# Two states at a time in the product with C of a Mamba scan, on one Trainium2 core

## The chip, the cores and the metric

The kernel runs on one core of a Trainium2 chip. Its engines are TensorE (PE in the profile), VectorE (DVE), ScalarE (ACT), GpSimd (POOL) and SyncE (SP), which here issues every DMA. They run side by side and are ordered by semaphores alone. The metric is the device time of one execution in microseconds (us); the median of several runs counts.

## What is computed

The input is x of 16 sequences of 256 tokens of 128 numbers. A modulated layer norm leads into a bidirectional Mamba block (each direction is a convolution over time, a selective scan with 16 states and a gate); its output is scaled and added to x. A second modulated norm leads into a mixture of eight experts, of which each token uses two. The scan of one direction, which is where this case happens:

```python
def step(h, ins):
    d_t, B_t, C_t, u_t = ins
    dA = jnp.exp(d_t[:, :, None] * A)
    h = h * dA + (d_t * u_t)[:, :, None] * B_t[:, None, :]
    y_t = jnp.einsum('bdn,bn->bd', h, C_t)
    return (h, y_t)
...
y = y + u * Dp
y = y * jax.nn.silu(z)
return jnp.einsum('bld,od->blo', y, outW)
```

## The kernel before, in words

The batch is cut into eight chunks of two sequences (512 tokens). Channels lie on partitions, in two halves of 128, so that one state of one direction is a tile of 128 x 1024. A chunk has 32 steps, one for each state of each direction: steps 0 to 15 for the forward direction, 16 to 31 for the backward one. A step t is made of:

- ScalarE's decay, `step` (L824): exp(delta x A) for the state, two activations into PSUM, in a ring of two buffers, so it waits for scan t-2.
- GpSimd's drive, `drive_step` (L1425): du x B, in a ring of four, so it waits for scan t-4.
- VectorE's scan, `scan` (L1094): h along time, into `state`, a ring of two (`SB`). It waits for decay, drive and for product t-2.
- VectorE's product with C, `times_c` (L1107, in the last half chunk L1103), called `hc` in the rows: state x C, into a ring of four. VectorE's order is scan t, then product t-1.
- TensorE's sum, `nsum` (L455): eight transposing matmuls add the product to y in `yT` (PSUM). Before the first of a direction `skip_sum` (L447) starts y with u x D.
- SP's loads of the rows of B and C for later steps (L331, L341), each spread over all partitions.

Everything else is a "piece" that is hung into this row of steps. Tables at the head of the file say behind which step each engine does which piece: `PE_SIDE`, `ACT_SIDE`, `DVE_PRE`, `DVE_SIDE`, `POOL_SIDE` and `SP_SIDE`, and for the last chunk `PE_LAST` and so on. On TensorE a piece's name is followed by the PSUM bank that it fills, and it waits until the bank's former use has been emptied. In an iteration i the pieces of three chunks meet: the backward direction of chunk i and the forward one of chunk i+1 are prepared (conv, u, z, xd, dt, sp..., de, du), and chunk i-1 is finished (yb, y, out, att, res, xn2, ln2T, mod2, router, routeA, routeB, hid, raw, gelu, eo, comb, finish). uF0 is the forward direction's silu of the first half of the channels; spFexp, spFadd and spFln are its softplus, deF0 and deF1 the transposes of the result and their copies to `delta`; duF is delta x u on GpSimd; gateB and gateF multiply y by silu(z) (L1116) into `gT`, from which yb transposes back. hid0a is half of the hidden layer of expert 0, raw or gelu its way to SBUF, eo0 the expert's output and comb0 its weighted sum on VectorE (L1172). Routing is routeA and routeB (L1136 to L1156). Iterations 2 to 6 are one hardware loop on each engine; 0, 1 and 7 are written out.

`BESIDE` is a table of rules for the drives. With b the entry of a step, the drive of step t waits until product t-b-2 is done, so that it starts beside a scan:

```python
beside = int(BESIDE.get(NS * d + n, "0"))
if beside and head > RING:
    pool.wait_ge(hc_done, t - beside - 1)
```

In the end of the program the last chunk is finished in halves of one sequence, with the same pieces by other names (tgate, tyb, tout, tatt, tres, th, te).

## Time and profile before

| | before |
|---|---|
| runs | 1256.47 us median of 3 (1256.3 to 1256.59) |
| profiled execution, its own time | 1255.68 us |
| its span on the core | 1253.9 us |
| VectorE busy | 1099.3 us, 88% |
| TensorE busy | 932.9 us, 74% |
| ScalarE busy | 887.3 us, 71% |
| GpSimd busy | 742.3 us, 59% |

The rows further down come from one profiled execution. Busy time of GpSimd and VectorE holds time in which an instruction had been started and was held by the other engine. In a list in order of time a row has its start, its length, engine, line, operation and tiles, a count, and in brackets the idle time ahead of it with what ended it. In a row of a group the busy total, the mean in ns, and the idle time ahead with its causes stand between the bars.

### The profile page before, as it was taken

What the parts mean: (1) busy time and instruction counts of PE and PEld (TensorE: products, weight loads), DVE (VectorE), ACT (ScalarE), POOL (GpSimd) and SP (SyncE); (2) the same over time, 40 slices, a digit from 0 to 9 for tenths busy, and PEclk for the clock granted to TensorE, in tenths of its full rate; (3) what the DMA queues carried; (4) which work ended last, traced back from release to release, by engine and by line L of the source; (5) the groups of instructions that cost most, each with busy time, mean ns of one, the idle gap of its engine ahead of it and who ended that gap; (6) DMA issues with size and microseconds to landing.
All of it is one profiled execution on the core that took longest, in us unless ns stands there. A gap on an engine that the chain in (4) does not pass through costs nothing.

```text
span 1253.9 us, 16974 instructions
## 1 busy us (share of the span) xinstructions
PE 932.9 (74%) x5128; PEld 691.3 (55%) x5128; DVE 1099.3 (88%) x1185; ACT 887.3 (71%) x1319; POOL 742.3 (59%) x360
## 2 busy tenths in 40 slices
PE   6666657687868868668676887768776787766778
PEld 4465545555556555546445664555555566455557
DVE  1799999989988979999799997999979999999874
ACT  6675658868686876958678586876858688685653
POOL 0667577465866577555584557746576466756440
PEclk9777779899979999889898998889988899987889
DMA  4344334243353433433444342624325233434300
GB/s 172 126 119 134 119 131 137 91 134 112 111 167 108 124 111 127 118 116 112 110 136 115 104 135 84 164 87 131 117 91 169 92 114 118 141 112 125 102 26 9
DMA packets 82541, 145.75 MB, mean 116 GB/s; under 512 B 8880, under 2 KB 17328, under 8 KB 82352
## 3 DMA queue, kind: packets, MB, share of 16 engines
q1 hardware_dynamic: 82480, 145.08, 37.8%
q8 instruction: 21, 0.34, 0.1%
q14 instruction: 40, 0.33, 0.1%
HBM read 141.90 MB, written 3.15 MB: 116 GB/s over the span
## 4 chain that ended last, share of the span: by engine, by line
PE 26%; DVE 21%; issue 20%; ACT 14%; POOL 2%; DMA 1%; DVEq 1%; ACTq 0%; POOLq 0%; SPq 0%
DVE hc L1107 8%; PE yT L455 7%; DVE state L1094 6%; ACT decay L824 5%; PE bank L553 5%; PE bank L559 4%; DVE acc L1172 3%; PE bank L404 2%; ACT L824 2%; PE bank L437 2%; DMA x_in<-x_l 1%; PE bank L419 1%; DVE hc L1103 1%; PE bank L412 1%; DVE pick L1154 1%
## 5 line engine op out<-in xcount | busy, mean ns | idle before, releaser
L1425 POOL TENSOR_TENSOR drive<-du,b_sb 128x1024 f32<-128x1024 f32 x240 | 603.2, 2528 | 417.3 <-DVE hc L1107 384.5
L1094 DVE TENSOR_TENSOR_SCAN state<-decay,drive 128x1024 f32<-128x1024 f32 x256 | 585.7, 2288 | 56.0 <-issue 15.1
L824 ACT ACTIVATE decay<-delta,amat 128x510 f32<-128x510 f32 x480 | 309.9, 680 | 165.0 <-DVE state L1094 164.1
L1107 DVE TENSOR_TENSOR hc<-state,c_sb 128x1024 f32<-128x1024 f32 x240 | 337.3, 1405 | 1.8 <-PE yT L455 1.1
L455 PE MATMUL yT<-wt,hc 128*128 128x128 f32 x1920 | 276.8, 303 | 69.8 <-DVE hc L1107 69.6
L455 PEld LDWEIGHTS yT<-wt,hc 128*128 128x128 f32 x1920 | 251.6, 159 | 113.8 <-DVE hc L1107 80.1
L553 PE MATMUL bank<-h2T,wt 128*128 128x512 f32 x222 | 124.4, 668 | 91.1 <-DVE acc L1170 35.9
L404 PE MATMUL bank<-hT,wconv 128*128 128x512 f32 x256 | 123.7, 633 | 0.7 <-issue 0.7
L559 PE MATMUL bank<-wt,g 128*128 128x128 f32 x880 | 108.4, 277 | 17.8 <-ACT g L879 12.8
L559 PEld LDWEIGHTS bank<-wt,g 128*128 128x128 f32 x880 | 102.3, 192 | 27.8 <-ACT g L879 20.3
L553 PEld LDWEIGHTS bank<-h2T,wt 128*128 128x128 f32 x222 | 38.3, 205 | 125.2 <-DVE acc L1170 41.7
L824 ACT ACT_TABLE_LOAD x76 | 97.5, 1283 | 1.3
L404 PEld LDWEIGHTS bank<-hT,wconv 128*128 128x128 f32 x256 | 50.8, 207 | 57.6 <-issue 57.2
L1172 DVE SCALAR_TENSOR_TENSOR acc<-bank,wexp,acc 128x128 f32<-128x128 f32 x192 | 53.8, 341 | 24.8 <-PE bank L559 23.9
L1420 POOL TENSOR_TENSOR drive<-du,b_sb 128x1024 f32<-128x1024 f32 x16 | 39.4, 2480 | 29.7 <-DVE hc L1103 24.9
L869 ACT COPY g<-bank 128x512 f32<-128x512 f32 x55 | 32.1, 583 | 32.9 <-PE bank L553 32.4
L527 PE MATMUL bank<-wt,gT 128*128 128x128 f32 x120 | 21.3, 304 | 36.5 <-DVE gT L1116 18.0
L1406 POOL TENSOR_TENSOR du<-delta,u 128x1024 f32<-128x1024 f32 x15 | 43.3, 2888 | 6.2 <-ACT delta L788 6.2
L527 PEld LDWEIGHTS bank<-wt,gT 128*128 128x128 f32 x120 | 13.8, 151 | 55.7 <-ACT u L753 24.7
L393 PE MATMUL bank<-wt,xn 128*128 128x128 f32 x60 | 13.3, 363 | 36.7 <-ACT szT L759 36.6
L412 PE MATMUL bank<-wt,hT 128*128 128x256 f32 x128 | 33.5, 392 | 8.6 <-ACT u L753 8.6
L426 PE MATMUL bank<-dtwb,xdbl 9*128 9x256 f32 x128 | 34.7, 401 | 3.6 <-ACT xdbl L776 3.6
(217 smaller groups left out, 1215.3 us busy)
## 6 DMA issues: line engine op xcount, KB each, us to landing
b_sb<-bc_rows SPq DMA_DIRECT2D x256, 256.0 KB, 3.4
c_sb<-bc_rows SPq DMA_DIRECT2D x256, 256.0 KB, 3.5
wt<-wpack SPq DMA_DIRECT2D x1, 2304.0 KB, 10.3
x_in<-x_l SPq DMA_DIRECT2D x8, 256.0 KB, 4.9
x<-x_l SPq DMA_DIRECT2D x7, 256.0 KB, 2.7
out_l<-acc SPq DMA_DIRECT2D x7, 256.0 KB, 6.2
bc_rows<-xdbl SPq DMA_DIRECT2D x16, 64.0 KB, 3.2
wt<-wpack SPq DMA_DIRECT2D x1, 966.0 KB, 5.3
```

What stands on the lines that cost most here:

```text
L404: last = nc.tensor.matmul(dst, wconv[:, d, j, k * P:(k + 1) * P], hT[:, :, at:at + SEQ], start=(j == 0), stop=(j == TAPS - 1))
L412: last = nc.tensor.matmul(dst[:, h * DI:(h + 1) * DI], hT[:, b, at:at + P], inw[:, d, DI:2 * DI], start=True, stop=True)
L455: last = nc.tensor.matmul(yT[:, s, k * P:(k + 1) * P], hc[:, n % HB, k, s * P:(s + 1) * P], ident, start=False, stop=(n == NS - 1 and k == ...
L553: nc.tensor.matmul(dst, w1[:, e, k * P:(k + 1) * P], h2T[:], start=True, stop=True).then_inc(h_full, 1)
L559: mm = nc.tensor.matmul(dst[:, s * DM:(s + 1) * DM], g[:, e % GB, k, s * P:(s + 1) * P], w2[:, e, k, :], start=(k == 0), stop=(k == KF - 1))
L824: nc.scalar.activation(seqs(decay, r)[:, k, :, here], delta[:, d, k, :].rearrange("p (b t) -> p b t", b=CB)[:, :, here], ACT.Exp, scale=am ...
L1094: nc.vector.tensor_tensor_scan(state[:, n % SB, :][:, rng], decay[:, n % DRING, :][:, rng], drive[:, r, :][:, rng], 0.0, ALU.mult, ALU.add ...
L1107: nc.vector.tensor_tensor(hc[:, n % HB].rearrange("p k (b t) -> p k b t", b=CB), seqs(state, n % SB), c_sb[:, n % CRING, :].rearrange("p ( ...
L1172: nc.vector.scalar_tensor_tensor(out=acc[:, s, :], in0=part, scalar=wexp[:, s, e:e + 1], in1=acc[:, s, :], op0=ALU.mult, op1=ALU.add).then ...
L1406: nc.gpsimd.tensor_tensor(du[:, d], delta[:, d], u[:, d], ALU.mult).then_inc(du_done, 1)
L1420: nc.gpsimd.tensor_tensor(pairs(drive, r), du[:, d, :, b * SEQ:(b + 1) * SEQ].unsqueeze(1) .to_broadcast([P, 2, ND, SEQ]), b_sb[:, r, :].r ...
L1425: nc.gpsimd.tensor_tensor(seqs(drive, r), du[:, d].rearrange("p k (b t) -> p k b t", b=CB), b_sb[:, r, :].rearrange("p (b t) -> p b t", b= ...
```

## The change

Products with C are made for two states in one instruction of 128 x 2048, behind every second scan; `state` becomes a ring of four. TensorE adds both behind that. The gate is written over `szT`, so `gT` goes; `xn2` shares `xn` and `att` shares `h2T`, with waits for their readers (in the last chunk `att` and the accumulator lie in `du` instead). The tables of pieces, the drives' rules and the loads' places are new. Further hunks only rename tiles or put `du`, `xn` or `szT` in place of the tiles that went.

```diff
-SB = 2
+SB = 4
...
-PE_SIDE = {0: "convB0/0 ybB0/0 convB1/1 ybB1/1", 1: "out/0 xdB/1 attT/0 dtB0/1", 3: "dtB1/1 zB0/0", 5: "zB1/1 gr0/1 ln2T/0", 7: "ln1T/1", 8: "hid0a/1", 9: "router/0 hid0b/0 deB0/1 deB1/0 hid1a/1 gr1/1", 11: "eo0/0 hid1b/1 hid2a/0", 14: "eo1/0", 15: "gr2/0", 16: "hid2b/1 gr3/1 ybF0/0 ybF1/0 convF0/1 convF1/0 zF0/1 zF1/0", 17: "xdF/1", 20: "hid3a/0 hid3b/1", 21: "dtF0/1 dtF1/0", 23: "eo2/1", 24: "eo3/0 hid4a/1 hid4b/0 hid5a/1", 25: "hid5b/0", 26: "eo4/1", 27: "eo5/0 deF0/1 deF1/0 hid6a/1 hid6b/0 hid7a/1 hid7b/0 eo6/1 eo7/0"}
-ACT_SIDE = {3: "uB0", 4: "yB0 uB1", 5: "yB1", 6: "att xdB dtB0", 7: "dtB1 spBexp", 8: "xn2", 9: "zB0 zB1 gr0 xn1", 10: "mod2", 11: "spBadd mod1", 12: "raw0a spBln uDB raw0b", 13: "deB0", 14: "gapexp deB1 gelu0 gr1 gelu1a", 15: "gelu1b", 16: "raw2a gr2", 19: "gr3 yF0 raw2b yF1", 21: "uF0 uF1 zF0 zF1", 23: "xdF gelu2 gelu3a gelu3b", 24: "dtF0", 25: "dtF1 spFexp spFadd", 27: "raw4a raw4b gelu4 gelu5a gelu5b", 29: "spFln uDF", 31: "deF0 deF1 raw6a raw6b gelu6 gelu7a gelu7b"}
+PE_SIDE = {0: "convB0/1 ybB0/0 convB1/1 ybB1/0", 2: "out/0 xdB/1 attT/0 dtB0/1", 3: "dtB1/1", 4: "zB0/0", 7: "zB1/1 gr0/1 ln2T/0", 8: "ln1T/1", 9: "hid0a/1 router/1 hid0b/0 deB0/1 deB1/0 gr1/1 hid1a/1", 10: "hid1b/1 eo0/0", 12: "gr2/1 eo1/1 hid2a/0", 16: "hid2b/1 gr3/1 ybF0/0 ybF1/0 convF0/1 convF1/0 zF0/1 zF1/0", 18: "xdF/0", 20: "hid3a/0 hid3b/1", 22: "dtF0/1 dtF1/0", 23: "eo2/1 eo3/0 hid4a/1 hid4b/0 hid5a/1 hid5b/0", 24: "eo4/1", 26: "eo5/0 deF0/1 deF1/0 hid6a/1 hid6b/0 hid7a/1 hid7b/0 eo6/1 eo7/0"}
+ACT_SIDE = {3: "uB0 yB0", 4: "uB1 yB1", 6: "att xdB dtB0", 7: "dtB1", 8: "xn2 spBexp", 9: "zB0 zB1 xn1", 10: "mod2", 11: "gr0 mod1", 12: "raw0a spBadd spBln uDB raw0b", 13: "gapexp deB0", 14: "deB1 gr1 gelu0 gelu1a", 16: "gelu1b", 18: "raw2a raw2b", 19: "gr2 yF0 yF1", 20: "gr3", 21: "uF0 uF1 zF0 zF1", 23: "xdF gelu2 gelu3a gelu3b", 24: "dtF0", 25: "dtF1 spFexp spFadd", 27: "raw4a raw4b gelu4 gelu5a gelu5b", 28: "uDF spFln", 30: "deF0 deF1 raw6a raw6b gelu6 gelu7a gelu7b"}
-DVE_SIDE = {5: "ln1 res", 11: "routeA", 12: "routeB", 14: "comb0", 16: "comb1", 24: "comb2", 25: "comb3", 27: "comb4", 28: "comb5", 31: "comb6 comb7"}
-POOL_SIDE = {5: "finish", 9: "root", 15: "duB", 31: "duF"}
-BESIDE = {0: "3", 2: "2", 3: "3", 4: "2", 5: "2", 6: "2", 7: "3", 8: "2", 9: "3", 10: "3", 11: "3", 12: "3", 13: "3", 14: "2", 15: "2", 16: "2", 17: "1", 18: "2", 19: "2", 20: "2", 21: "2", 22: "3", 23: "1", 24: "1", 25: "1", 26: "2", 27: "2", 28: "1", 29: "2", 30: "3", 31: "1"}
-SP_SIDE = {7: "x1", 8: "x_in", 9: "store", 13: "rowsB", 27: "rowsF"}
-PE_LAST = {0: "convB0/0 ybB0/0 convB1/1 ybB1/1", 1: "out/0 xdB/1 attT/0 dtB0/1", 3: "dtB1/1 zB0/0", 5: "zB1/1 ln2T/0", 8: "hid0a/1", 9: "router/0 hid0b/0 deB0/1 deB1/0 hid1a/1", 11: "eo0/0 hid1b/1 hid2a/0", 14: "hid2b/0 eo1/1", 16: "ybF0/1 ybF1/1", 19: "hid3a/1 hid3b/0 eo2/1", 20: "eo3/0", 21: "hid4a/1", 22: "hid4b/0 hid5a/1 hid5b/0", 24: "eo4/1 tyb0/0", 25: "eo5/y0", 26: "tout0/0", 27: "tatT0/y0 hid6a/1", 28: "hid6b/y0 hid7a/1 tln0/y0", 29: "hid7b/0", 30: "eo6/1", 31: "trt0/y0 eo7/0 th00/1"}
-ACT_LAST = {3: "uB0", 4: "yB0 uB1", 5: "yB1", 6: "att xdB dtB0", 7: "dtB1 spBexp", 8: "xn2", 9: "zB0 zB1", 10: "mod2", 11: "uDB spBadd", 12: "spBln raw0a gapexp raw0b", 13: "deB0", 14: "deB1 gelu0 gelu1a gelu1b", 15: "raw2a", 18: "raw2b yF0 yF1", 21: "gelu2 gelu3a gelu3b", 25: "raw4a raw4b", 26: "gelu4 gelu5a gelu5b", 27: "ty0", 28: "tatt0", 29: "raw6a", 30: "raw6b txn0", 31: "gelu6 gelu7a gelu7b tmod0"}
+DVE_SIDE = {5: "ln1 res", 11: "routeA", 13: "routeB", 15: "comb0", 16: "comb1", 24: "comb2", 25: "comb3", 27: "comb4", 28: "comb5", 31: "comb6 comb7"}
+POOL_SIDE = {4: "finish", 9: "root", 15: "routed duB", 30: "duF"}
+BESIDE = {0: "3", 1: "3", 3: "3", 4: "3", 5: "2", 6: "3", 7: "3", 10: "2", 11: "3", 12: "3", 15: "3", 16: "3", 17: "2", 18: "3", 19: "2", 20: "1", 21: "3", 22: "1", 23: "3", 24: "1", 25: "3", 26: "2", 27: "3", 31: "2"}
+SP_SIDE = {2: "x_in", 6: "x1", 9: "store", 11: "rowsB", 24: "rowsF"}
+PE_LAST = {0: "convB0/1 ybB0/0 convB1/1 ybB1/0", 2: "out/0 xdB/1 attT/0 dtB0/1", 3: "dtB1/1", 4: "zB0/0", 7: "zB1/1 ln2T/0", 9: "hid0a/1 router/1 hid0b/0 deB0/1 deB1/0 hid1a/1", 10: "hid1b/1 eo0/0", 12: "eo1/1 hid2a/0", 16: "hid2b/1 ybF0/0 ybF1/1", 18: "hid3a/1 hid3b/0", 20: "eo2/1 eo3/0", 21: "hid4a/1 hid4b/0", 22: "hid5a/1 hid5b/0", 24: "tyb0/y0", 25: "tout0/y0 eo4/1 eo5/0", 26: "tatT0/y0", 27: "hid6a/1 hid6b/0", 28: "hid7a/1 hid7b/0", 29: "tln0/y0", 30: "eo6/1 eo7/0 trt0/y0", 31: "th00/1"}
+ACT_LAST = {3: "uB0 yB0", 4: "uB1 yB1", 6: "att xdB dtB0", 7: "dtB1", 8: "xn2 spBexp", 9: "zB0 zB1", 10: "mod2", 12: "raw0a spBadd spBln uDB raw0b", 13: "gapexp deB0", 14: "deB1 gelu0 gelu1a", 16: "gelu1b", 17: "raw2a raw2b", 18: "yF0 yF1", 21: "gelu2 gelu3a gelu3b", 25: "raw4a raw4b", 26: "gelu4 gelu5a gelu5b", 27: "ty0", 28: "tatt0", 29: "raw6a raw6b", 31: "txn0 tmod0 gelu6 gelu7a gelu7b"}
-DVE_LAST = {5: "res", 11: "routeA routeB", 13: "comb0", 16: "comb1", 23: "comb2 comb3", 27: "comb4 comb5", 28: "tres0", 31: "tra0 comb6 comb7"}
-POOL_LAST = {5: "finish", 9: "root", 14: "duB", 30: "troot0"}
+DVE_LAST = {5: "res", 11: "routeA", 13: "routeB", 15: "comb0", 16: "comb1", 22: "comb2 comb3", 27: "comb4 comb5", 28: "tres0", 31: "comb6 comb7 tra0"}
+POOL_LAST = {4: "finish", 9: "root", 15: "routed duB", 31: "troot0"}
...
+ACT_ORDER = [piece for step in sorted(ACT_SIDE) for piece in ACT_SIDE[step].split()]
+XN2_FIRST = ACT_ORDER.index("xn2") < ACT_ORDER.index("xn1")
...
-        gT = sb("gT", [P, TT, DI])
-        xn2 = sb("xn2", [P, TT, DM])
-        att = sb("att", [P, CT])
+        att = h2T
...
+        bank.update(spare)
-        acc_t = xn
-        bank.update(spare)
+        att_t, acc_t = du[:, 0, 0], du[:, 0, 1].rearrange("p (s d) -> p s d", s=TT)
...
-            def y_back(dst, q, k):
+            def y_back(dst, q, d, k):
-                    last = nc.tensor.transpose(dst[:, s * P:(s + 1) * P], gT[:, s, k * P:(k + 1) * P], ident)
+                    last = nc.tensor.transpose(dst[:, s * P:(s + 1) * P], szT[:, d, s, k * P:(k + 1) * P], ident)
...
                 q0 = 2 * i
                 for s in range(NSTEP):
                     t = NSTEP * i + s
-                    if s > 0:
-                        if s % NS == 1:
-                            skip_sum(q0 + s // NS, first=(first and s == 1))
-                        if last and s > NS:
-                            nsum_pair(t - 1, s - 1 - NS)
-                        else:
-                            nsum(t - 1, q0 + (s - 1) // NS, (s - 1) % NS)
-                    elif not first:
-                        nsum(t - 1, q0 - 1, NS - 1)
+                    if s % NS == 1:
+                        skip_sum(q0 + s // NS, first=(first and s == 1))
+                    if s % 2 == 0 and not (first and s == 0):
+                        for n in (s - 2, s - 1):
+                            if last and n >= NS:
+                                nsum_pair(NSTEP * i + n, n - NS)
+                            else:
+                                nsum(NSTEP * i + n, q0 + n // NS, n % NS)
                     for piece in (PE_LAST if last else PE_SIDE).get(s, "").split():
                         use, of = piece.split("/")
                         if use not in skip:
...
-            nsum_pair(NSTEP * NCH - 1, NS - 1)
+            for m in (NS - 2, NS - 1):
+                nsum_pair(NSTEP * LC + NS + m, m)
...
+                    seen = c - 1 if XN2_FIRST else c - 2
+                    if not (isinstance(c, int) and seen <= 0):
+                        act.wait_ge(ln2_full, seen)
...
             def silu_z(src, q, d, b):
                 act.wait_ge(z_full, CB * q + b + 1)
                 if not (isinstance(q, int) and q < 2):
-                    act.wait_ge(gate_done, q - 1)
+                    act.wait_ge(yb_full, ND * (q - 1))
                 nc.scalar.activation(szT[:, d, 2 * b:2 * b + 2, :], src.rearrange("p (h e) -> p h e", h=2),
                                      ACT.Silu).then_inc(sz_done, 1)
 
...
                 act.wait_ge(out_full, c + 1)
                 if not first_chunk(c):
                     act.wait_ge(attT_full, c)
+                    act.wait_ge(h_full, NE * KF * c)
+                    act.wait_ge(router_full, c)
                 for b in range(CB):
                     nc.scalar.activation(att[:, b * SEQ:(b + 1) * SEQ], src[:, b * SEQ:(b + 1) * SEQ], ACT.Identity,
                                          scale=mods[:, 2, bass.ds(CB * c + b, 1)]).then_inc(att_done, 1)
...
                 act.wait_ge(root_s, ROOT * (c + 3))
                 if not first_chunk(c):
                     act.wait_ge(ln2_full, c)
+                if isinstance(c, int) and c >= NCH - 2:
+                    act.wait_ge(ln1_full, NCH)
+                else:
+                    act.wait_ge(ln1_full, c + 2 if XN2_FIRST else c + 3)
                 for s in range(TT):
-                    nc.scalar.activation(xn2[:, s, :], x1[:, s, :], ACT.Identity, scale=rstd[:, 1, s:s + 1],
+                    nc.scalar.activation(xn[:, s, :], x1[:, s, :], ACT.Identity, scale=rstd[:, 1, s:s + 1],
                                          bias=shift[:, 1, s:s + 1]).then_inc(xn2_done, 1)
 
             def modulate2(src, c):
                 act.wait_ge(ln2_full, c + 1)
-                if not first_chunk(c):
-                    act.wait_ge(h_full, NE * KF * c)
+                act.wait_ge(attT_full, c + 1)
                 for b in range(CB):
                     nc.scalar.activation(h2T[:, b * SEQ:(b + 1) * SEQ], src[:, b * SEQ:(b + 1) * SEQ], ACT.Identity,
                                          scale=mods[:, 4, bass.ds(CB * c + b, 1)],
...
                                              drive[:, r, :][:, rng], 0.0, ALU.mult, ALU.add).then_inc(scan_done, 1)
 
             def times_c(t, q, n, head):
-                dve.wait_ge(scan_done, t + 1)
-                dve.wait_ge(c_loaded[n % CRING], 16 * (NS // CRING * q + n // CRING + 1))
+                dve.wait_ge(scan_done, t + 2)
+                for m in (n, n + 1):
+                    dve.wait_ge(c_loaded[m % CRING], 16 * (NS // CRING * q + m // CRING + 1))
                 if head >= HB:
-                    dve.wait_ge(summed, t - HB + 1)
+                    dve.wait_ge(summed, t + 2 - HB)
                 if first_chunk(q - 2 * LC - 1):
-                    nc.vector.tensor_tensor(hc[:, n % HB].rearrange("p j (k t) -> p j k t", k=ND), pairs(state, n % SB),
-                                            c_sb[:, n % CRING, :].rearrange("p (j t) -> p j t", j=2).unsqueeze(2)
-                                            .to_broadcast([P, 2, ND, SEQ]), ALU.mult).then_inc(hc_done, 1)
+                    nc.vector.tensor_tensor(hc[:, n % HB:n % HB + 2].rearrange("p m j (k t) -> p (m j) k t", k=ND),
+                                            state[:, n % SB:n % SB + 2, :].rearrange("p m (j k t) -> p (m j) k t", j=2, k=ND),
+                                            c_sb[:, n % CRING:n % CRING + 2, :].rearrange("p m (j t) -> p (m j) t", j=2)
+                                            .unsqueeze(2).to_broadcast([P, 4, ND, SEQ]), ALU.mult).then_inc(hc_done, 2)
                     return
-                nc.vector.tensor_tensor(hc[:, n % HB].rearrange("p k (b t) -> p k b t", b=CB), seqs(state, n % SB),
-                                        c_sb[:, n % CRING, :].rearrange("p (b t) -> p b t", b=CB).unsqueeze(1)
-                                        .to_broadcast([P, ND, CB, SEQ]), ALU.mult).then_inc(hc_done, 1)
+                nc.vector.tensor_tensor(hc[:, n % HB:n % HB + 2],
+                                        state[:, n % SB:n % SB + 2, :].rearrange("p j (k c) -> p j k c", k=ND),
+                                        c_sb[:, n % CRING:n % CRING + 2, :].unsqueeze(2).to_broadcast([P, 2, ND, CT]),
+                                        ALU.mult).then_inc(hc_done, 2)
 
             def gate_y(q, d):
                 dve.wait_ge(summed, NS * (q + 1))
                 dve.wait_ge(sz_done, CB * (q + 1))
-                if not (isinstance(q, int) and q == 0):
-                    dve.wait_ge(yb_full, ND * q)
-                nc.vector.tensor_tensor(gT[:], yT[:], szT[:, d], ALU.mult).then_inc(gate_done, 1)
+                nc.vector.tensor_tensor(szT[:, d], yT[:], szT[:, d], ALU.mult).then_inc(gate_done, 1)
 
             def residual(src, c):
                 dve.wait_ge(attT_full, c + 1)
...
-                    if s > 0:
-                        if s % NS == 1:
-                            skip_sum(q0 + s // NS, first=(first and s == 1))
-                        if last and s > NS:
-                            nsum_pair(t - 1, s - 1 - NS)
-                        else:
-                            nsum(t - 1, q0 + (s - 1) // NS, (s - 1) % NS)
-                    elif not first:
-                        nsum(t - 1, q0 - 1, NS - 1)
+                    if s % NS == 1:
+                        skip_sum(q0 + s // NS, first=(first and s == 1))
+                    if s % 2 == 0 and not (first and s == 0):
+                        for n in (s - 2, s - 1):
+                            if last and n >= NS:
+                                nsum_pair(NSTEP * i + n, n - NS)
+                            else:
+                                nsum(NSTEP * i + n, q0 + n // NS, n % NS)
```

## Rows read from the trace of the kernel before

**Rows 1.** The page: span, busy time, and three of its groups

```profile
span 1253.9 us, 16974 instructions
...
PE 932.9 (74%) x5128; PEld 691.3 (55%) x5128; DVE 1099.3 (88%) x1185; ACT 887.3 (71%) x1319; POOL 742.3 (59%) x360
...
L824 ACT ACTIVATE decay<-delta,amat 128x510 f32<-128x510 f32 x480 | 309.9, 680 | 165.0 <-DVE state L1094 164.1
...
L824 ACT ACT_TABLE_LOAD x76 | 97.5, 1283 | 1.3
...
b_sb<-bc_rows SPq DMA_DIRECT2D x256, 256.0 KB, 3.4
```

**Rows 2.** VectorE by line and form: busy us, mean ns, idle ahead and its causes

```profile
L1094 DVE TENSOR_TENSOR_SCAN state<-decay,drive 128x1024 f32<-128x1024 f32 x256 | 585.7, 2288 | 56.0 <-issue 15.1 <-ACT decay L824 14.3 <-POOL drive L1425 4.9
L1107 DVE TENSOR_TENSOR hc<-state,c_sb 128x1024 f32<-128x1024 f32 x240 | 337.3, 1405 | 1.8 <-PE yT L455 1.1
L1172 DVE SCALAR_TENSOR_TENSOR acc<-bank,wexp,acc 128x128 f32<-128x128 f32 x192 | 53.8, 341 | 24.8 <-PE bank L559 23.9
...
L1154 DVE TENSOR_TENSOR pick<-pick 128x32 f32<-128x32 f32 x7 | 11.5, 1646 | 0.0
...
L1336 DVE TENSOR_TENSOR du<-delta,u 128x512 f32<-128x512 f32 x2 | 1.4, 692 | 23.6 <-ACT delta L788 23.6
...
L1156 DVE TENSOR_TENSOR wexp<-pick,gate 128x32 f32<-128x32 f32 x7 | 1.3, 192 | 0.2
```

**Rows 3.** VectorE in order of time, chunk 4

```profile
623.52 1.20 DVE L1116 TENSOR_TENSOR gT<-yT,szT 128x1024 f32<-128x1024 f32 x1
624.64 1.22 DVE L1107 TENSOR_TENSOR hc<-state,c_sb 128x1024 f32<-128x1024 f32 x1
625.96 2.29 DVE L1094 TENSOR_TENSOR_SCAN state<-decay,drive 128x1024 f32<-128x1024 f32 x1
...
629.53 2.29 DVE L1094 TENSOR_TENSOR_SCAN state<-decay,drive 128x1024 f32<-128x1024 f32 x1
...
680.48 2.29 DVE L1094 TENSOR_TENSOR_SCAN state<-decay,drive 128x1024 f32<-128x1024 f32 x1
682.69 1.20 DVE L1107 TENSOR_TENSOR hc<-state,c_sb 128x1024 f32<-128x1024 f32 x1
683.99 2.29 DVE L1094 TENSOR_TENSOR_SCAN state<-decay,drive 128x1024 f32<-128x1024 f32 x1
...
694.11 1.21 DVE L1107 TENSOR_TENSOR hc<-state,c_sb 128x1024 f32<-128x1024 f32 x1
```

**Rows 4.** GpSimd in order of time, from 691 us

```profile
691.88 7.97 POOL L1425 TENSOR_TENSOR drive<-du,b_sb 128x1024 f32<-128x1024 f32 x3 [5.51 <-DVE hc L1107]
```

**Rows 5.** Chunk 4 in stretches: length; PE, PEld, DVE, ACT, POOL busy; clock, DMA share, GB/s

```profile
617.80:647.10 29.30, 23.06 (x87) 12.83 (x88) 27.85 (x36) 17.61 (x25) 19.10 (x9) 0.88 0.44 138
647.10:708.60 61.50, 42.63 (x235) 33.69 (x234) 57.77 (x61) 45.16 (x69) 34.88 (x19) 0.86 0.40 109
708.60:733.40 24.80, 21.67 (x134) 16.26 (x133) 22.86 (x18) 21.96 (x30) 15.22 (x7) 1.00 0.35 111
733.40:768.00 34.60, 26.01 (x176) 20.10 (x174) 27.96 (x35) 26.40 (x37) 23.24 (x9) 1.00 0.38 124
sum 150.20, PE 113.37 PEld 82.89 DVE 136.43 ACT 111.13 POOL 92.45; mean PE 28.34 PEld 20.72 DVE 34.11 ACT 27.78 POOL 23.11
```

**Rows 6.** TensorE behind the jump; below, its busy time, granted clock, DMA share, GB/s

```profile
621.27 1.97 PE L455 MATMUL yT<-wt,hc 128*128 128x128 f32 x8 [5.30 <-DVE hc L1107]
...
621.00:624.00 3.00, 2.73 (x10) 0.50 0.33 106
```

**Rows 7.** ScalarE in order of time, end of chunk 3

```profile
602.41 1.05 ACT L788 COPY delta<-bank 128x512 f32<-128x512 f32 x2
...
610.36 1.30 ACT L824 ACTIVATE decay<-delta,amat 128x510 f32<-128x510 f32 x2
```

**Rows 8.** VectorE in order of time, the loop's jump

```profile
617.80 2.29 DVE L1094 TENSOR_TENSOR_SCAN state<-decay,drive 128x1024 f32<-128x1024 f32 x1 [3.73 <-issue]
```

21 lines of the change are left out of this document (10 added, 11 removed).

## The prediction

> **What bounds the kernel now.** The page comes first [rows 1]: VectorE is busy for 88% of the span, GpSimd for 59%, and GpSimd's time holds waits. The groups by form [rows 2] say with what: 256 scans of 2.29 us and 256 products with C of 1.4 us (240 in the row, 16 more in the last half chunk) are 945 of VectorE's 1099 us. Then VectorE's order of time [rows 3]. A step without a drive beside its product goes from scan to scan in 3.51 us (680.48 to 683.99): 2.21 us from the scan's start to the product's, 1.30 from there to the next scan, though the product lasts 1.20. That scan waits on the product just in front of it (two states in the ring). Where nothing waits on the instruction in front, as at the gate, the next one starts 0.08 us before the end (1.20 long, 1.12 to the next). With a drive beside the scan the step is 3.57 us (625.96 to 629.53).
>
> GpSimd's order [rows 4] shows why drives have rules. A drive takes 2.35 us, next to a scan it costs nothing, but a product and a drive exclude each other: three drives that were free to run took 7.97 us, of which 3 x 2.35 are 7.05, since a product of 1.21 us had come between them; and the products' mean of 1405 ns against 1200 undisturbed is 49 us over the 240. The routing's sum over 32 elements took 1.65 us on average, its neighbour of the same size 0.19 [rows 2], for the same reason. The Trainium skill says of this (SBUF — State Buffer, Who interferes with whom) that a VectorE instruction with two SBUF inputs and a GpSimd one that reads SBUF block each other for their whole length; the rows agree, the scan with one input in PSUM being free of it.
>
> The work repeats in chunks; I cut chunk 4, of 150.2 us, into four stretches [rows 5]: steps 0 to 5, steps 6 to 19, steps 20 to 25, and the rest up to the next chunk's scan 0. The share of VectorE is 95, 94, 92 and 81%. ScalarE's is 60 and 73% in the first two, but 89% and 76% in the last two, where it is idle only at the very end, behind its last decays. So VectorE bounds the first two thirds and ScalarE is nearly level in the last third: a saving on VectorE is not worth the same everywhere.
>
> **The products.** Per two steps, VectorE spends 2 x 3.51 = 7.02 us now. After: two scans that start 2.20 apart, with no wait on the instruction in front (four states), so 4.40; and one product of 2048 elements. No row has one. Bounds: 512 elements take 0.69 us [rows 2] and 1024 take 1.20, so another 1024 at that slope (0.51 per 512) gives 2.22 us; the other end is two products, 2.40. I take 2.22, less the 0.08 overlap: 2.14. Sum 6.54, a saving of 0.48 us a pair; with 2.40 and the gaps kept it would be 7.02 - 2 x 2.21 - 2.50 = 0.10. The range runs from 0.10 to 0.48, so 13 to 61 us over 128 pairs. The Trainium skill (VectorE: DVE Perf Modes, The TRN2 errata) has (N+151)/0.96 ns for such an instruction, by which the pair takes 2.29 us, and (The DRAIN you can't avoid) that a semaphore between VectorE instructions costs nothing. By the two together the saving is about 0.16 us a pair, an estimate of 20 us in all; the 1.30 against 1.12 us of rows 3 speaks against the second.
>
> **The drives.** Behind a pair, two drives start: 0.03 + 2 x 2.35 = 4.73 us, where two scans last 4.40. A single drive overhangs its scan by 2.38 - 2.20 = 0.18 and cost the product 0.06 [rows 3], so 0.12 of a drive's end does no harm; two overhang by 0.33 and cost about 0.2. Net of the old 2 x 0.06 that is 0.1 us a pair, 1 us a chunk. Without a rule (steps 2, 8, 9, 13, 14, 28 to 30) a drive may meet a pair: then a pair is held by up to 2.3 us, but one that already waits goes first, as rows 4 show. "routed" keeps du off the routing's small operations; there the sum's 1.65 us should fall to 0.2, and others like it: some 3 us a chunk.
>
> **The stretches of one chunk**, with scan 0's start as zero and each engine's order followed with the durations above. Steps 0 to 5, now 29.3 us. The pair (30,31) ends at 4.4, 1.0 later than product 31 now, and the gate needs both states' sums on TensorE. Those of one state, eight matmuls, take 1.97 us there, at a granted clock of 0.50, its lower level (1.2 GHz), behind 5.3 us of idle [rows 6]. Now the gate just hides them behind scan 1; for two states 3.9 us of them end at 8.4, and the gate, due at 6.6, waits 1.8. The convolutions, the out-projection and the residual follow. The new bank order (yB0 behind uB0, yB1 behind uB1) lets each transpose of y go right behind its convolution, which gives back most: I get 29.8, with one product of 1.3 still owed.
>
> Steps 6 to 19, now 61.5: 14 scans (30.8), seven pairs (15.0), the gate, two combines and the routing (6.0) are 51.8 us. To that come waits: about 2 for decay 10 behind ScalarE's xn, z and table loads, 1.0 for a routing operation behind drive 14, 1.5 for pairs that meet a drive, 0.7 for decay 15: 57.0. Gone are comb1's wait and the routing's stalls. The owed product is paid here. Steps 20 to 25, now 24.8: ScalarE sets the pace. Decays 22 and 24 stand behind silu and gelu, and the copy xdF behind sums that wait for both z fills on TensorE: 25.7.
>
> Steps 26 to 31 and the loop's jump, now 34.6. deF0 to gelu7b now stand behind decay 31; after, ahead of it. From the first delta copy to the end of the next decay are 602.41 to 611.66, 9.25 us [rows 7]. From scan 25's end ScalarE has decay 27 (1.36), raw4a to gelu5b with a table load (to 6.0), load and decay 28 (8.7), uDF and the Ln between two loads (13.6), decays 29 and 30 (16.3); the copies start there and decay 31 is ready at about 25.3. VectorE has comb3, scan 26, a pair, scan 27, comb4, scan 28, a pair, comb5 (14.2), waits 0.7 for decay 29, then scans 29 and 30 and a pair: 21.5. Scan 31 is held 3.8 us. duF, one step earlier, and drive 31 behind it end at 24.1, below that. In return the last combines find their experts done (the combines' waits for TensorE are 23.9 us in all, 3.4 a chunk [rows 2]), and the wait of 3.73 at the loop's jump stays [rows 8]. 33.3, and one product less done.
>
> Sum: +0.5 - 4.5 + 0.9 - 1.3 = -4.4 us, with the owed products cancelling over the period. Six chunks (1 to 6): -26.4. Chunk 0 has no pieces of a chunk before and is nearly scans and products: 16 x 0.48 less 1 and less the late du, -5. Chunk 7 has the halved pieces: -4.4, and +1 for a second sum ahead of its last gate. Sum -34.8. Walks miss small hold-ups; I keep 32. The profiled execution is 1255.7 us (span 1253.9), 0.8 below the median: 1256.5 - 32 = 1224.
>
> **What costs nothing.** The gate written over szT: same size, and its input from PSUM keeps it clear of the drives as now; szT's next z is six steps behind the transposes. Shared xn: xn1 waits for ln2T, which stands between the z copies on TensorE; about 1 us on ScalarE, counted in the wait for decay 10. att in h2T and its waits: the last hidden product lies six steps back. Loads: x_in goes out at step 2 in place of 8 and x1 at 6, behind the earlier finish, both well ahead of step 5's norms. rowsF at step 24 makes SP wait for xdF with b rows 25 and c rows 22 queued behind; they go out about 6 us ahead of their drive. If that cover went, a late row would hold a drive by its 3.4 us of landing [rows 1], once a chunk, 27 us.
>
> **Rivals.** (A) VectorE's saving shows nearly whole, because the waits I count fall together with ones that are there now: 128 x 0.48 - 8 of drives = 53 us, 1203. For it: 88% busy; against it: 89% of ScalarE in stretch 3. 15%. (B) The lock sets the pace: two drives and a pair exclude each other, 4.73 + 2.22 = 6.95 us against 7.14 now with two drives. That is 0.19 a pair, 24 us, and the losses of the last stretches (scan 31 held 3.8 less 2.5, xdF 1.3, seven times: 18) stand against it: 1250. Against it as a pace: a chunk has 32 x 2.35 + 16 x 2.22 = 111 us of such work in 145. 12%. (C) The gap of 0.1 us behind a product stays though nothing waits on it, and scans follow one another no closer than 2.3 us: only 2 x 1.20 - 2.22 = 0.18 is saved a pair, 23 us; with 18 of losses 1251. This is where the Trainium skill's VectorE: DVE Perf Modes (The DRAIN you can't avoid) would have it. 5%, as rows 3 show 1.12 behind the gate. (D) Slower: decay 31 behind deF0 to gelu7b. If the deltas' copies are 5 us later than I have them, scan 31 is held for the whole 9 us in place of 3.8: 7 x 5.2 = 36 on top of the forecast, 1260, and from 4.6 us of extra lateness the change is slower than before. For it: the copies wait for sums that wait for comb5 and the Ln, with no slack, and duF and drive 31 hang on the same copies. Against it: ScalarE's queue up to there holds nothing that it doesn't hold now. 13%. That the change doesn't do what it says (the drives' rules stay without effect, as most are met already) is within B.
>
> **Numbers.** The forecast, with 55%, spans 1208 to 1240. The range takes in A's end and most of B and C: 1202 to 1255; left out are D and a little below. By 0.2% (2.5 us, about what a measurement of this kernel can tell from no change): faster in the forecast, A and most of B and C, 83%; within 5%; slower 12%.
>
> **What would show it.** 128 products of 2.2 to 2.3 us, scans 2.20 apart behind one another, and VectorE busy near 1050 us. A wait of the gate for yT's sums near 1.8 us once a chunk. Scan 31 waiting for a decay, 3 to 4 us, seven times, while the waits of the last combines vanish. pick near 0.2 us. Chunks of about 146 us; stretch two should have gained most. Wrong if the pair takes 2.4 or more, if pairs are held by drives for over 1 us on average, or if scan 31 is held 8.

## The result, and the profile after

The changed kernel takes 1221.76 us (median of four runs, 1219.86 to 1224.79) against 1256.38 us for the kernel before beside it (1254.94 to 1256.59): a ratio of 0.9729, interval 0.9705 to 0.9753, so 34.6 us or 2.7% faster. Forecast were 1224 us and a range of 1202 to 1255. The profiled execution took 1223.07 us, with a span of 1221.3. The total fits within 3 us, but in part by luck, for misses in several places cancel; the rest of this text is about that.

The page's span, busy line, drives and instruction queue, against [rows 1]:

```profile
span 1221.3 us, 16818 instructions
...
PE 949.6 (78%) x5128; PEld 705.3 (58%) x5128; DVE 1048.1 (86%) x1057; ACT 889.4 (73%) x1321; POOL 752.5 (62%) x360
...
q14 instruction: 20, 0.16, 0.0%
```

VectorE works 51 us less, and 128 of its instructions have gone. The products make up 22.4 of the 51 us: they were busy for 337.3 + 22.2 and are now for 316.8 + 20.3. Three small operations of the routing (gap, gate and the sum pick, L1136, L1147 and L1154 before) make up 23.5 more, from 29.9 to 6.4, as the forecast had it from "routed", which keeps du off them. But it isn't "routed" alone: in the kernel further down with the drives' rules of before, which has it too, pick takes 2.23 us. The last line is a queue that carries instructions, with packets and MB behind its name; the kernel before has this one:

```profile
q14 instruction: 40, 0.33, 0.1%
```

VectorE by line and form, against [rows 2]:

```profile
L1102 DVE TENSOR_TENSOR_SCAN state<-decay,drive 128x1024 f32<-128x1024 f32 x256 | 581.5, 2279 | 84.9 <-ACT decay L827 57.7 <-ACT decay L816 16.8 <-POOL drive L1434 6.0
L1117 DVE TENSOR_TENSOR hc<-state,c_sb 128x2048 f32<-128x2048 f32 x120 | 316.8, 2640 | 0.7 <-DMA c_sb<-bc_rows 0.5 <-DVE state L1102 0.2
L1181 DVE SCALAR_TENSOR_TENSOR acc<-bank,wexp,acc 128x128 f32<-128x128 f32 x196 | 54.6, 340 | 8.1 <-PE bank L559 7.5
...
L1163 DVE TENSOR_TENSOR pick<-pick 128x32 f32<-128x32 f32 x7 | 1.3, 192 | 0.0
```

A pair of products takes 2.64 us on average, pick 0.19. The scans now wait for ScalarE's decays for 57.7 + 16.8 us, where it was 14.3, and the combines' wait for TensorE fell from 23.9 to 7.5. The gate waits 11.9 us for TensorE, where it waited for nothing, and the residual 7.2, where it was 1.5. The 15.1 us of "issue" have gone.

VectorE in order of time around the second jump of the loop, where chunk 4 begins, against [rows 3] and [rows 8]:

```profile
596.46 2.29 DVE L1102 TENSOR_TENSOR_SCAN state<-decay,drive 128x1024 f32<-128x1024 f32 x1 [3.36 <-ACT decay L816]
598.67 2.26 DVE L1181 SCALAR_TENSOR_TENSOR acc<-bank,wexp,acc 128x128 f32<-128x128 f32 x8
600.85 2.28 DVE L1102 TENSOR_TENSOR_SCAN state<-decay,drive 128x1024 f32<-128x1024 f32 x1
603.04 2.27 DVE L1117 TENSOR_TENSOR hc<-state,c_sb 128x2048 f32<-128x2048 f32 x1
605.23 2.28 DVE L1102 TENSOR_TENSOR_SCAN state<-decay,drive 128x1024 f32<-128x1024 f32 x1
609.16 1.22 DVE L1125 TENSOR_TENSOR szT<-yT,szT 128x1024 f32<-128x1024 f32 x1 [1.66 <-PE yT L455]
...
634.01 4.46 DVE L1102 TENSOR_TENSOR_SCAN state<-decay,drive 128x1024 f32<-128x1024 f32 x2
638.39 2.27 DVE L1117 TENSOR_TENSOR hc<-state,c_sb 128x2048 f32<-128x2048 f32 x1
640.58 2.28 DVE L1102 TENSOR_TENSOR_SCAN state<-decay,drive 128x1024 f32<-128x1024 f32 x1
...
646.09 2.29 DVE L1102 TENSOR_TENSOR_SCAN state<-decay,drive 128x1024 f32<-128x1024 f32 x1 [3.23 <-ACT decay L827]
648.29 3.94 DVE L1117 TENSOR_TENSOR hc<-state,c_sb 128x2048 f32<-128x2048 f32 x1
```

From the scans at 634.01 to the one at 640.58 are 6.57 us for two steps, against 7.02: 0.45 saved. The gate waits 1.66 us, scan 31 waits 3.36, scan 10 waits 3.23, and the pair behind it is held by a drive (3.94 in place of 2.27). And scan 0 starts at 600.85 with no wait at all: the 3.73 us at the jump [rows 8] are not there.

Chunk 4 in the same four stretches as [rows 5]:

```profile
600.85:629.62 28.77, 22.49 (x85) 13.27 (x85) 24.72 (x33) 16.53 (x24) 20.24 (x10) 0.88 0.46 140
629.62:688.20 58.58, 44.88 (x240) 34.79 (x241) 55.11 (x53) 45.91 (x71) 36.27 (x18) 0.83 0.38 112
688.20:713.60 25.40, 24.05 (x124) 16.96 (x122) 21.14 (x15) 22.12 (x30) 15.34 (x8) 0.93 0.41 129
713.60:743.60 30.00, 25.84 (x182) 20.78 (x182) 25.84 (x30) 26.58 (x37) 22.56 (x9) 1.00 0.46 125
```

Forecast were 29.8, 57.0, 25.7 and 33.3 us: 145.8 against 142.75. The 3.73 us at the jump, forecast to stay, are more than that difference of 3.0. By chunks, from one scan 0 to the next (the last row is from chunk 7's scan 0 to the end of the span):

| chunk | before, us | after, us | difference | forecast |
|---|---|---|---|---|
| 0 | 132.5 | 130.7 | -1.8 | -5 |
| 1 | 146.35 | 144.42 | -1.9 | -4.4 |
| 2 | 147.7 | 143.27 | -4.4 | -4.4 |
| 3 | 150.19 | 141.5 | -8.7 | -4.4 |
| 4 | 150.1 | 142.75 | -7.35 | -4.4 |
| 5 | 150.44 | 142.11 | -8.3 | -4.4 |
| 6 | 146.28 | 141.56 | -4.7 | -4.4 |
| 7 and the end | 189.3 | 194.0 | +4.7 | -3.4 |

Chunks 2 to 5 end with one of the four jumps. Without the jumps' 3.78, 3.73, 3.64 and 3.93 us of before, chunks 3 to 5 gained 5.0, 3.7 and 4.4 us and chunk 6 gained 4.7, near the 4.4 worked out, and chunk 2 only 0.6. So the jumps gave 15.1 us that were not forecast, chunks 0 to 2 gave 9.5 less than forecast, and the end lost 4.7 where 3.4 were to be won, 8.1 more. These misses nearly cancel, 15.1 against 17.6, so that the total comes near the forecast says little for the single steps.

### The profile page after: what moved, and what is told of

Same layout as the page of the kernel before. It is cut to its first block and busy times, and to the rows that moved or that the text cites. A ratio compares the mean times of both kernels' runs of the same rounds, so it can differ in the third digit from the quotient of the medians.

```text
span 1221.3 us, 16818 instructions
## 1 busy us (share of the span) xinstructions
PE 949.6 (78%) x5128; PEld 705.3 (58%) x5128; DVE 1048.1 (86%) x1057; ACT 889.4 (73%) x1321; POOL 752.5 (62%) x360
## 5 line engine op out<-in xcount | busy, mean ns | idle before, releaser
L1434 POOL TENSOR_TENSOR drive<-du,b_sb 128x1024 f32<-128x1024 f32 x240 | 616.9, 2597 | 319.7 <-DVE hc L1117 282.2
L1102 DVE TENSOR_TENSOR_SCAN state<-decay,drive 128x1024 f32<-128x1024 f32 x256 | 581.5, 2279 | 84.9 <-ACT decay L827 57.7
L455 PE MATMUL yT<-wt,hc 128*128 128x128 f32 x1920 | 265.6, 299 | 72.9 <-DVE hc L1117 72.8
L1117 DVE TENSOR_TENSOR hc<-state,c_sb 128x2048 f32<-128x2048 f32 x120 | 316.8, 2640 | 0.7 <-DMA c_sb<-bc_rows 0.5
L455 PEld LDWEIGHTS yT<-wt,hc 128*128 128x128 f32 x1920 | 244.7, 156 | 104.6 <-DVE hc L1117 77.7
L404 PE MATMUL bank<-hT,wconv 128*128 128x512 f32 x256 | 129.1, 656 | 13.3 <-ACT u L756 10.9
L559 PE MATMUL bank<-wt,g 128*128 128x128 f32 x896 | 116.7, 289 | 24.2 <-ACT g L887 19.9
L559 PEld LDWEIGHTS bank<-wt,g 128*128 128x128 f32 x896 | 111.3, 203 | 38.1 <-ACT g L887 27.8
L1415 POOL TENSOR_TENSOR du<-delta,u 128x1024 f32<-128x1024 f32 x15 | 35.3, 2355 | 53.9 <-ACT delta L791 48.9
L1429 POOL TENSOR_TENSOR drive<-du,b_sb 128x1024 f32<-128x1024 f32 x16 | 41.3, 2601 | 26.8 <-DVE hc L1112 24.3
L756 ACT ACTIVATE u<-bank,wt 128x512 f32<-128x512 f32 x32 | 21.7, 687 | 30.3 <-PE bank L404 30.1
L823 ACT ACTIVATE decay<-delta,amat 128x255 f32<-128x255 f32 x64 | 26.5, 464 | 13.5 <-DVE state L1102 13.5
L437 PE MATMUL bank<-wt,sp_r 128*128 128x128 f32 x128 | 24.2, 322 | 15.6 <-ACT sp L799 8.0
```

The lines of the kernel that those rows point to most:

```text
L404: last = nc.tensor.matmul(dst, wconv[:, d, j, k * P:(k + 1) * P], hT[:, :, at:at + SEQ], start=(j == 0), stop=(j == TAPS - 1))
L455: last = nc.tensor.matmul(yT[:, s, k * P:(k + 1) * P], hc[:, n % HB, k, s * P:(s + 1) * P], ident, start=False, stop=(n == NS - 1 and k == ...
L559: mm = nc.tensor.matmul(dst[:, s * DM:(s + 1) * DM], g[:, e % GB, k, s * P:(s + 1) * P], w2[:, e, k, :], start=(k == 0), stop=(k == KF - 1))
L1102: nc.vector.tensor_tensor_scan(state[:, n % SB, :][:, rng], decay[:, n % DRING, :][:, rng], drive[:, r, :][:, rng], 0.0, ALU.mult, ALU.add ...
L1117: nc.vector.tensor_tensor(hc[:, n % HB:n % HB + 2], state[:, n % SB:n % SB + 2, :].rearrange("p j (k c) -> p j k c", k=ND), c_sb[:, n % CR ...
L1415: nc.gpsimd.tensor_tensor(du[:, d], delta[:, d], u[:, d], ALU.mult).then_inc(du_done, 1)
```

## The experiments

Theory 1 of the expectations is the prediction's account, with the jump and the end as the table above shows them. Every ratio is against the kernel before on the same chip; with after beside it, its 1221.76 us stand against 1256.38.

**Single products with the new tables, with four states and with two.** The product of one state comes back behind every scan, in VectorE's and TensorE's order; all other things are those of after.

```diff
-                    if s % 2 == 0 and not (first and s == 0):
-                        times_c(t - 2, 2 * i + (s - 2) // NS, (s - 2) % NS, s - 2 if first else HB)
+                    if not (first and s == 0):
+                        times_c(t - 1, 2 * i + (s - 1) // NS, (s - 1) % NS, s - 1 if first else HB)
```

The second one also has `SB = 2`.

> The changed kernel with its tables, the gate in place and the ring of four states, but a product of 128x1024 behind every scan again, with TensorE's sums one state at a time. Theory 1 (the ring, which takes the wait on the instruction in front away, carries the gain, and the double length only a little): in the changed kernel a pair of steps without stalls goes 2.20 + 2.19 + 2.18 = 6.57 us; with single products and no wait it would be 2 x (2.20 + 1.12) = 6.64 us, 0.07 more, 9 us over 128 pairs at most, and the gate would no longer wait 1.2 to 1.7 us for two sums in each chunk, which gives back up to 12 us: 1212 to 1231 us. Theory 2 (the double length carries it, 0.4 us a pair): 1255 us or more.

Measured: 1241.73 us, ratio 0.9892 (0.9867 to 0.9916).

> As single4, with the ring of two states of the kernel before, so that each scan waits on the product just in front of it. Theory 1: the step goes back from 3.32 to 3.51 us where nothing stalls, 0.19 x 256 = 49 us on VectorE, of which the stretches that ScalarE paces swallow a third: 30 to 45 us above single4. Theory 2: within 5 us of single4.

Measured: 1288.21 us, ratio 1.0247 (1.023 to 1.0264). The two products with C, four states first, then two:

```profile
L1115 DVE TENSOR_TENSOR hc<-state,c_sb 128x1024 f32<-128x1024 f32 x240 | 369.4, 1539 | 14.0 <-PE yT L455 11.7 <-issue 1.4 <-DVE state L1102 0.8
```

```profile
L1115 DVE TENSOR_TENSOR hc<-state,c_sb 128x1024 f32<-128x1024 f32 x240 | 418.9, 1746 | 9.5 <-PE yT L455 8.7 <-DMA c_sb<-bc_rows 0.8
```

The ring alone is worth 46.5 us here, a little over the 30 to 45 that were expected. But the expectation had it all from the wait on the product in front, and the rows show a second part that it left out: the products are busy 49.5 us less, held for a shorter time by drives. How the 46.5 us divide is not shown. With two states the new tables make single products slower than the kernel before (ratio 1.0247).

The pair is worth another 20 us, which was not expected: four states and single products should have come near after. The mean says where. An undisturbed product takes 1.20 us, so 240 of 1.539 are held for 81 us; 120 pairs of 2.640, undisturbed 2.27, for 44. The pair saves 37 us of holding and, with its own 2.27 against 2 x 1.20, 16 more; the product's wait of 11.7 us for TensorE goes too. Against that the scans wait for decays and drives for 81 us in after and 53 here, and after's gate waits 11.9 us and its residual 7.2 for TensorE, where here neither waits over 0.1. The balance of these, some 18 us, is near the 20 measured. Why the pairs are held less is my reading and was not tested by itself: two scans in a row leave room for nearly two drives; one scan between two products leaves room for one that already overhangs.

**The ring with the old tables.** All tables of pieces, the rules and the loads as before, and single products, but the ring of four and the gate in place. Against the kernel before, the edit comes to this, beside the tiles that were renamed or shared to make room, with the waits for their readers:

```diff
-SB = 2
+SB = 4
...
-                nc.vector.tensor_tensor(gT[:], yT[:], szT[:, d], ALU.mult).then_inc(gate_done, 1)
+                nc.vector.tensor_tensor(szT[:, d], yT[:], szT[:, d], ALU.mult).then_inc(gate_done, 1)
```

> The kernel before with one thing of the change: the ring of four states (and the gate written over szT, xn and h2T shared, which make the room). Single products, all tables of before. Theory 1 (the wait on the product just in front is worth 0.19 us a step, and the old tables were no hindrance to it): 0.19 x 256 = 49 us of VectorE's time less what ScalarE's stretches swallow, 1215 to 1232 us. Rival (the ring is worth little without the new tables): over 1245 us.

Measured: 1238.45 us, ratio 0.9858 (0.9837 to 0.988). A step takes 3.32 us, and the jump's wait is still there:

```profile
612.11 2.29 DVE L1102 TENSOR_TENSOR_SCAN state<-decay,drive 128x1024 f32<-128x1024 f32 x1 [3.92 <-issue]
614.32 1.20 DVE L1115 TENSOR_TENSOR hc<-state,c_sb 128x1024 f32<-128x1024 f32 x1
615.43 2.28 DVE L1102 TENSOR_TENSOR_SCAN state<-decay,drive 128x1024 f32<-128x1024 f32 x1
```

From the scan to the next are 3.32 us, not 3.51 [rows 3], so the 0.19 us behind each product were the wait on it. The whole is 17 us faster than before, between the two theories' ranges: 49 us on VectorE were worked out, and more of it than expected came back as other waits.

That is half as much as the whole change gains, but it isn't half of that gain. In the profiled executions this kernel is 13.7 us ahead of before: chunks 0 and 7 gain 10.9 (6.6 and 4.3), chunks 1 to 6 together 4.0, and the start loses 1.2; the whole change gains 35.3 us in chunks 1 to 6 and loses 2.9 in those two. With the new tables the same ring was worth 46.5 us, 4.7 to 8.3 in each of chunks 1 to 6. So what the ring is worth depends on the tables. Beside the four-state kernel above (1241.73) this one shows that, once there are four states, the new tables bring nothing to single products.

**Pairs with the old tables.** The reverse: pairs and ring of after, all tables of before.

> The changed kernel (pairs, ring of four, gate in place) with all the tables of pieces, loads and drives' rules of the kernel before. Theory 1 (most of the gain is the ring's and the pairs', the tables add little): 1222 to 1238 us. Rival (the new places carry it, since rules made for single products let drives meet the pairs): over 1245 us, with products of over 2.9 us on average in place of 2.64.

Measured: 1365.0 us, ratio 1.0858 (1.0839 to 1.0878). The rival's time came, but not for its reason: the pairs take 2.350 us on average, less than in after, and not over 2.9. Scans wait 88.6 us for decays, 45.9 for drives, and 24.4 with no cause shown. So pairs can't be had with all tables of before. Which of them stand in the way, the next two tell in part; pairs with the old places of the pieces and no rules were not run, so what the new places are worth by themselves is not shown.

**The drives' rules.** In one kernel the table is empty, in the other it is that of before; nothing else differs from after.

```diff
-BESIDE = {0: "3", 1: "3", 3: "3", 4: "3", 5: "2", 6: "3", 7: "3", ...
+BESIDE = {}
```

```diff
+BESIDE = {0: "3", 2: "2", 3: "3", 4: "2", 5: "2", 6: "2", 7: "3", ...
```

> The changed kernel without any rule for the drives. Theory 1 (rules keep drives beside scans; free drives meet pairs and hold them up to 2.3 us): the products' mean rises from 2.64 us to over 3.1, 10 to 40 us more. Rival (drives and pairs line up by themselves, since a pair that waits goes first): within 5 us.

Measured: 1222.16 us, ratio 0.9718 (0.9695 to 0.9741), the same as after. The pairs' mean is 2.619 us, so the rival held.

> The changed kernel with the drives' rules of the kernel before, all else new. Theory 1: the new rules are worth something since a threshold that falls on the second of a pair now means the pair: 3 to 15 us more, products' mean over 2.75 us. Rival (the rules' places don't matter): within 3 us.

Measured: 1328.49 us, ratio 1.0571 (1.0549 to 1.0593): 107 us slower than after, far from what either theory had. VectorE by form and three rows of its order:

```profile
L1102 DVE TENSOR_TENSOR_SCAN state<-decay,drive 128x1024 f32<-128x1024 f32 x256 | 583.6, 2284 | 198.1 <-ACT decay L827 107.8 <-POOL drive L1434 46.6 <-issue 25.6
L1117 DVE TENSOR_TENSOR hc<-state,c_sb 128x2048 f32<-128x2048 f32 x120 | 291.9, 2433 | 0.0
```

```profile
671.29 2.51 DVE L1117 TENSOR_TENSOR hc<-state,c_sb 128x2048 f32<-128x2048 f32 x1
676.03 2.29 DVE L1102 TENSOR_TENSOR_SCAN state<-decay,drive 128x1024 f32<-128x1024 f32 x1 [2.24 <-POOL drive L1434]
...
700.36 2.29 DVE L1102 TENSOR_TENSOR_SCAN state<-decay,drive 128x1024 f32<-128x1024 f32 x1 [7.00 <-ACT decay L827]
```

The pairs are held less than in after (2.433). What costs is the opposite of a collision: where the rule's product is the first of a pair, the drive now waits for the whole pair, one scan later, and starts late. A scan then waits for that drive or for one behind it, as at 676.03. But much of the time goes a longer way. Behind drives 8 and 9 in GpSimd's queue stands "root", the norm's reciprocal root, which ends with `shift`; ScalarE's xn2 waits for that, and decay 9 stands behind xn2. ScalarE's waits of this kind (total, times, longest), with the old rules, then in after:

```profile
ACT xn L858 <- POOL shift L1393: 72.6, 7, 10.9
```

```profile
ACT xn L858 <- POOL shift L1393: 12.1, 7, 1.9
```

ScalarE waits 60 us more for these small operations, and scan 9 waits 7.00 us for its decay, where in after it waits for nothing. In chunks 2 to 5 the steps 8 to 10 are 7.4 us longer than in after, about half of what a chunk loses. In the kernel with all tables of before this wait is 69.3 us. Without any rule nothing is lost: a drive that meets a pair waits or is waited for, and the total comes out the same. The new placement of the rules was needed only against the old one.

**Single products, four states, new tables, old rules.** To see if the rules made the four-state kernel slow.

> As single4 (1241.7 us), with the drives' rules of the kernel before, which were made for single products. It asks how much of single4's distance to the changed kernel is the rules' and not the pairs'. Theory 1 (rules have to fit the products: in single4 products took 1.54 us on average, held by drives): the mean falls below 1.45 us and the time to 1222 to 1236 us. Rival (the pairs are worth the whole 20 us): within 3 us of single4.

Measured: 1257.77 us, ratio 1.0019 (1.0004 to 1.0033). Both theories missed: the old rules make single products 16 us slower as well, in these tables, and the products' mean hardly falls, from 1.539 to 1.529 us. The combines wait 13.6 us for TensorE (9.3 without this step) and the scans 50.5 for decays (38.1). That the new rules were to blame is out; why just these pieces and these rules do badly together was not followed further.

**Where the jump's wait went.** Two waits that are always met are added to each step on VectorE: no work, only a longer program.

```diff
                     scan(t, 2 * i + s // NS, s // NS, s % NS, s if first else RING)
+                    for _ in range(2):
+                        dve.wait_ge(wconv_s, 4)
```

> The changed kernel with two more waits in each step of VectorE's program, on a semaphore that has long had its value: no work, but a longer loop. It asks why the wait of 3.7 us at the loop's jump is gone. Theory 1 (the loop's program had to be fetched again at each of the four jumps and now is short enough not to be): the wait of about 3.7 us comes back four times, and more than the 20 packets of the second instruction queue, so 1230 to 1240 us. Rival (it is gone because scan 31 is held just in front of the jump): no wait at the jump, 1222 to 1226 us.

Measured: 1238.86 us, ratio 0.9864 (0.984 to 0.9887). Theory 1 holds. Its instruction queue and two of its four jumps:

```profile
q14 instruction: 41, 0.34, 0.1%
```

```profile
462.96 2.29 DVE L1102 TENSOR_TENSOR_SCAN state<-decay,drive 128x1024 f32<-128x1024 f32 x1 [2.84 <-issue]
...
609.13 2.29 DVE L1102 TENSOR_TENSOR_SCAN state<-decay,drive 128x1024 f32<-128x1024 f32 x1 [2.23 <-POOL drive L1436]
```

All four jumps wait again, 2.84, 2.23, 3.23 and 2.06 us; at two of them the drive, itself waiting for VectorE, is the last named. Chunks 2 to 5 are 13.5 us longer than in after, chunks 1 and 6 only 2.2. Scan 31 is held for its decay in this kernel as it is in after (17.3 and 16.8 us in all), so the rival is out. And the queue of instructions is back from 20 packets to 41. In all kernels with single products it had 40, and all of them wait at the four jumps; in all other kernels with pairs it had 20 or 21, and none waits there.

When the packets come settles it. From the kernel before, the queue from 463 to 470 us, around the first jump; then both of after's queues in use from 450 to 900 us, which hold three whole chunks and all four jumps:

```profile
q14 instruction: 3, 0.02, 1.4%
```

```profile
q1 hardware_dynamic: 30564, 55.53, 41.9%
q8 instruction: 1, 0.02, 0.0%
```

Before, three packets of instructions come at the jump, two of them within VectorE's wait from 463.8 to 467.6 us, and 18 from 460 to 920 us. In after none comes on q14 in that time, nor from 430 to 1057 us (q8 has 21 packets in every kernel here; it is q14 whose packets follow VectorE's program). With the two more waits a step there are 16 from 460 to 900 us. So the wait is the time to bring in the program again at the jump, and where VectorE's loop is short enough it isn't brought in again at all. Where between the two lengths the step lies was not tried.

**Decay 31 ahead of the deltas' copies.** Only deF0 to gelu7b on ScalarE go back behind step 31.

```diff
-    30: "deF0 deF1 raw6a raw6b gelu6 gelu7a gelu7b"
+    31: "deF0 deF1 raw6a raw6b gelu6 gelu7a gelu7b"
```

> The changed kernel with ScalarE's deF0 to gelu7b back behind decay 31 in the steps up to the last chunk. Theory 1 (scan 31's wait of 3.36 us is that order's price, and the last combines' waits and the late du come in its place): scan 31 no longer waits for a decay, comb6 and comb7 wait 2 to 3 us a chunk, and the time changes by -10 to +5 us. Rival (the held scan hides the loop's jump): the wait of 3.7 us at the jump comes back four times, +5 to +15 us.

Measured: 1229.73 us, ratio 0.9782 (0.9761 to 0.9803), 7 to 8 us slower than after, by the ratios and by the times. VectorE's waits:

```profile
DVE state L1102 <- ACT decay L827: 53.3, 30, 4.9
DVE state L1102 <- POOL drive L1434: 28.7, 16, 4.5
```

The 16.8 us for decay 31 are gone, and 22.7 more for drives come: duF waits for the same copies, and drive 31 stands behind duF on GpSimd. Scan 31 is still held, now 4.5 us a chunk and for its drive, in place of 3.36 for its decay. The combines don't wait longer (8.0 us in all, 7.5 in after), against theory 1, and no wait at the jump comes back, against the rival.

**The end of the program.** In the last chunk, the last pair and its sums go ahead of the combines and transposes of step 31, on VectorE and TensorE; the rest is after.

```diff
+                    if last and s == NSTEP - 1:
+                        times_c(NSTEP * NCH - 2, 2 * NCH - 1, NS - 2, HB)
                     for piece in (DVE_LAST if last else DVE_SIDE).get(s, "").split():
```

> The changed kernel with the last pair of products, and TensorE's sums of it, ahead of comb6, comb7 and the last chunk's first routing. In the changed kernel that pair stands behind comb6's wait of 4.12 us for TensorE and the last gate comes 18.0 us after the last scan's start, against 10.8 before. Theory 1 (this order costs the end about 5 us): the gate comes 4 to 7 us earlier and the whole is 3 to 7 us faster, 1215 to 1219 us. Rival (the first half's hidden layers, which then stand behind the sums, set the end): within 2 us.

Measured: 1214.91 us, ratio 0.9663 (0.9646 to 0.9681), 7 us below after. After, then this kernel, from the last scan to the last gate:

```profile
1165.65 2.28 DVE L1102 TENSOR_TENSOR_SCAN state<-decay,drive 128x1024 f32<-128x1024 f32 x1
1172.04 1.13 DVE L1181 SCALAR_TENSOR_TENSOR acc<-bank,wexp,acc 128x128 f32<-128x128 f32 x4 [4.12 <-PE bank L559]
...
1177.61 2.28 DVE L1112 TENSOR_TENSOR hc<-state,c_sb 128x2048 f32<-128x2048 f32 x1
1183.65 0.69 DVE L1190 TENSOR_TENSOR szT<-yT,szT 128x512 f32<-128x512 f32 x1 [3.77 <-PE yT L467]
```

```profile
1166.04 2.27 DVE L1103 TENSOR_TENSOR_SCAN state<-decay,drive 128x1024 f32<-128x1024 f32 x1
1168.40 2.29 DVE L1113 TENSOR_TENSOR hc<-state,c_sb 128x2048 f32<-128x2048 f32 x1
...
1178.03 0.68 DVE L1191 TENSOR_TENSOR szT<-yT,szT 128x512 f32<-128x512 f32 x1
```

The last gate came 18.0 us behind the last scan, now 12.0; before the change it was 10.8. The last pair had stood behind comb6, which waits 4.12 us for its expert, and behind the routing of the last half chunk. The last single product stood behind the same pieces before the change, but there the combines waited for nothing at that place and only the routing did, 1.53 us. With the new tables and single products (four states) the gate comes 15.4 us behind the last scan, comb6 waiting 3.12. So of the 7.2 us by which it comes later than before the change, 4.6 come with the new tables and 2.6 with the pairs.

**Two steps further from there.** Both have the end of the kernel just told. The first also has gateB behind scan 2 (`DVE_PRE = {2: "gateB", ...}`, in the last chunk too).

> As tail (1214.9 us), with gateB behind scan 2 in place of scan 1 in every chunk. The gate waits 1.2 to 1.7 us a chunk for the sums of two states, which TensorE takes at its lower clock. Theory 1 (scan 2 hides the wait, and the transposes of y have slack of some 0.6 us): 5 to 12 us less, 1203 to 1210 us. Rival (the gate starts the chain to the residual, and each us of delay there comes back at step 5): 1213 to 1220 us, with a longer wait of the residual.

Measured: 1211.12 us, ratio 0.9643 (0.9624 to 0.9662), between the two theories' ranges. It is the lowest time here, 3.8 us below the kernel without this step, but the two intervals overlap, so that this step gains anything is not shown clear of the noise. The gate's waits fell from 12.9 to 2.7 us, and the scans' waits for decays took most of it:

```profile
DVE state L1103 <- ACT decay L828: 63.7, 37, 3.7
```

In the kernel without this step it is 56.8, and the residual's wait went from 7.2 to 8.0. The second has deF0 to gelu7b and duF both behind step 31.

> As tail (1214.9 us), with deF0 to gelu7b behind decay 31 and duF behind drive 31. With the first alone (def31, 1229.7 us) scan 31's wait for its decay went, but scans waited 28.7 us for drives, 6.0 in the changed kernel. Theory 1 (drive 31 stood behind duF, which waited for the later copies): these waits fall below 8 us and the whole comes to 1198 to 1212 us. Rival (the last experts, which are then later, set the end of a chunk in its place, comb6 and comb7 waiting as before the change): 1212 to 1222 us, with these combines waiting over 2 us a chunk.

Measured: 1214.86 us, ratio 0.9676 (0.9657 to 0.9695), the same as without, as the rival had it. VectorE's waits:

```profile
DVE acc L1182 <- PE bank L559: 30.7, 17, 4.5
DVE state L1103 <- POOL drive L1436: 8.6, 12, 2.6
```

Scan 31 no longer waits, and scans wait little for drives, but comb6 waits 3.1 to 4.5 us a chunk for TensorE (the combines' waits are 4.4 us in all without this step, now 30.7), whose experts wait for the GELUs that now come behind decay 31. In each of the three orders of ScalarE's work at the chunk's end someone waits.

## Why the prediction came out, and where its steps failed

The account of the middle chunks, pairs against held scans and gates, holds. The nearness of the total doesn't follow from it alone: 15.1 us that were not forecast stand against 17.6 that did not come.

**The rhythm of a pair: right.** 0.48 us a pair were worked out and 0.45 measured. The pair's length was taken as 2.22 us and is 2.27, and its successor starts 0.08 to 0.09 before its end. The row shows 2.27. The Trainium skill (VectorE: DVE Perf Modes, The TRN2 errata) gives 2.29 by its formula, nearer than my slope. The 0.19 us behind each product, which rival C left in place, went as soon as the ring had four states. The Trainium skill (VectorE: DVE Perf Modes, The DRAIN you can't avoid) has a semaphore cost nothing extra in a chain of copies on VectorE. Here the rows of two states and of four differ, 3.51 us a step against 3.32, and the measurement decides.

**The drives: the sum fair, the reason wrong.** I counted 1 us a chunk for overhanging drives and 1.5 for pairs that meet one, about 20 us in all. Pairs are held for 44, but single products were held for 49 before, so nothing was lost by it. The rules I took for a benefit do nothing beside no rules. Half of rival B holds: rules without effect, as it said, but no pace set by the exclusion of products and drives.

**Stretch one: the wait right, the length not.** It was to grow from 29.3 us to 29.8 and shrank to 28.77; where that 1.0 us lies was not taken apart. The gate waits 1.66 us (1.8 forecast). TensorE's order of time shows both states' sums, against [rows 6]:

```profile
605.37 3.67 PE L455 MATMUL yT<-wt,hc 128*128 128x128 f32 x16 [4.72 <-DVE hc L1117]
```

```profile
605.37:609.04 3.67, 3.67 (x17) 3.67 (x18) 2.14 (x1) 1.48 (x3) 3.56 (x2) 0.50 0.42 132
```

3.67 us for sixteen, where 3.9 was taken, at a granted clock of 0.50 (the third number from the end), so still at the lower level.

**Stretch two: 1.6 us short.** Decay 10 came 3.23 us late in place of 2, and of the held pairs two cost 1.67 and 1.40 us (3.94 and 3.67 in place of 2.27), where 1.5 was allowed for all. Against that neither the 1.0 for a routing operation nor the 0.7 for decay 15 came; no scan from 11 to 19 waits over 0.1 us. The routing's operations fell by 3.4 us a chunk (3 forecast).

**Stretch three: right.** 25.4 against 25.7, with waits of 2.32 and 1.42 us of scans 22 and 24 for their decays, as placed.

**Stretch four: the mechanism right, the jump wrong.** ScalarE at the end of chunk 4, against [rows 7]:

```profile
729.83 0.58 ACT L791 COPY delta<-bank 128x512 f32<-128x512 f32 x1
...
737.73 1.30 ACT L827 ACTIVATE decay<-delta,amat 128x510 f32<-128x510 f32 x2
```

9.2 us from the first copy to the end of decay 31 (9.25 forecast), and scan 31 held for 3.36 (3.8). The stretch took 30.0 us, 33.3 were forecast. The failed step is "the wait of 3.73 at the loop's jump stays". I took a wait with no cause for a constant of the loop. It hung on the length of VectorE's program, which the change cuts, and four of them were 15.1 us. This is the largest miss, and it was in the change's favour.

**Chunk 7: wrong in sign.** The term was -4.4 "and +1 for a second sum ahead of its last gate". The sum was there, but ahead of it the last pair stood in VectorE's queue behind comb6, whose expert the new tables bring too late, and the last routing. I had priced the pair's work, and neither its place nor what the new order of experts does to comb6: 7 us, as the kernel with the pair in front shows, of a miss of 8.

**Chunks 0 to 2: too much counted.** -5 and twice -4.4, measured -1.8, -1.9 and, without the jump, -0.6. In chunk 0 pairs are held by drives for 11.2 us, which "nearly scans and products" left out. Chunks 1 and 2 were not taken apart; I had taken chunk 4 for all of them.

**What stays open.** The jump's 15.1 us come with the shorter program. For the rest no run gives each part a price of its own: the ring is worth 17 us with the old tables and 46.5 with the new ones, the new tables cost 31 us with two states and single products, bring nothing with four, and pairs were not run with the old places of the pieces and without the old rules.

## What to carry to other kernels

A ring of two that makes each instruction wait on the one just in front costs its latency every time, here 0.19 us a step; look at that first, it is one constant, and the room for it. Don't add up such parts, though: the same ring was worth 17 us with one order of the other work and 46.5 with another. An idle stretch of the engine that sets the pace with no cause named, at a loop's jump, is to be held against the engine's program length and the packets of the instruction queue, and when they come, before it is called fixed. When an instruction is merged with a later one, ask what it now stands behind in the last iteration, and rewrite every rule that counts such instructions. When a rule holds back an instruction, look at what stands behind it in its queue: the stale table cost 107 us, about half of it in a chunk by small operations behind held drives, and no table at all cost nothing.

## What the runs showed of the hardware

The jump of VectorE's loop costs 3.6 to 3.9 us with the program of before (40 packets of instructions), none in after (20 packets, none of them from 450 to 900 us, where the loop makes its four jumps), and 2.1 to 3.2 with two more met waits a step (41 packets). A scan starts 1.30 us behind the start of a product of 1.20 that it waits on, and 1.11 behind one that it doesn't. A product of 2048 elements takes 2.27 us where two of 1024 take 2.40.
